# The causal mask of the third query tile moves from TensorE to the VectorE instruction that takes the maxima, in an audio tower on one core

### What does this kernel compute?

```python
def _L0_attn_ref(x, wq, bq, wk, bk, wv, bv, wo, bo):
    b, s, d = x.shape                       # 32, 376, 256
    h, hd = (N_HEADS, HEAD_DIM)             # 16, 16
    q = (x @ wq + bq).reshape(b, s, h, hd).transpose(0, 2, 1, 3)
    k = (x @ wk + bk).reshape(b, s, h, hd).transpose(0, 2, 1, 3)
    v = (x @ wv + bv).reshape(b, s, h, hd).transpose(0, 2, 1, 3)
    scores = jnp.einsum('bhqd,bhkd->bhqk', q, k) / jnp.sqrt(jnp.float32(hd))
    causal = jnp.tril(jnp.ones((s, s), dtype=bool))
    scores = jnp.where(causal, scores, -jnp.inf)
    weights = jax.nn.softmax(scores, axis=-1)
    attn = jnp.einsum('bhqk,bhkd->bhqd', weights, v)
    attn = attn.transpose(0, 2, 1, 3).reshape(b, s, d)
    return attn @ wo + bo
h = h + _L0_attn_ref(_layernorm(h, axis=-1), ...)
```

### Which lines change?

For the third tile the two mask products are gone and the score product opens its bank itself. VectorE takes these maxima with one `tensor_tensor_reduce`, which adds a mask tile `late_keys` (0 or -3e38), scales by -1, keeps the minimum in the accumulator and writes its elements to a scratch tile `masked`. `late_keys` is made once ahead of the loop. The copy of the maxima's high part becomes a `tensor_tensor` maximum of the tile with itself. The visits of several dense products, ScalarE copies, page-clearing DMA issues, reciprocals, low parts and the residual are other ones.

```diff
--- before.py
+++ after.py
@@ -118,6 +118,8 @@
 
         own_row = sb("own_row", [P, 2, P], BF16)
         causal = sb("causal", [P, 2, 4, P], BF16)
+        late_keys = sb("late_keys", [P, S])
+        masked = sb("masked", [P, 2, S])
         band = sb("band", [P, BAND])
         strip_half = sb("strip_half", [P, 2])
         minus_half = sb("minus_half", [P, NT])
@@ -185,6 +187,7 @@
         max_scores = sem("max_scores")
         max_taken = sem("max_taken")
         max_hi = sem("max_hi")
+        late_set = sem("late_set")
         max_lo = sem("max_lo")
         max_turns = sem("max_turns")
         exp_scores = sem("exp_scores")
@@ -302,6 +305,11 @@
                                           compare_op=ALU.is_ge, fill=MASKED, base=64 * h,
                                           pattern=[[0, 4], [-1, P]], channel_multiplier=1).then_inc(idents, 1)
                 eng.wait_ge(idents, 9)
+                eng.memset(late_keys[:, :], 0.0).then_inc(late_set, 1)
+                eng.wait_ge(late_set, 1)
+                eng.affine_select(out=late_keys[:, :], in_=late_keys[:, :], compare_op=ALU.is_ge, fill=MASKED,
+                                  base=2 * P, pattern=[[-1, S]], channel_multiplier=1).then_inc(late_set, 1)
+                eng.wait_ge(late_set, 2)
                 eng.memset(minus_half[:, :], -0.5)
                 eng.memset(zeros[:, :], 0.0)
 
@@ -583,7 +591,7 @@
                     w = KEYS_OF[t]
                     rows, slot = slice(64 * (g % 2), 64 * (g % 2) + 64), 4 * (g // 2) + heads[m]
                     last = eng.matmul(ps[0:T[t], m * w:(m + 1) * w], q[rows, slot, t * P:t * P + T[t]],
-                                      k[rows, slot, 0:w], start=False, stop=(m == len(heads) - 1),
+                                      k[rows, slot, 0:w], start=(t == NT - 1), stop=(m == len(heads) - 1),
                                       skip_group_check=True)
                     if m == len(heads) - 1:
                         last.then_inc(max_scores, 1)
@@ -628,7 +636,8 @@
 
                     if st.maxima:
                         open_max(st, g, u)
-                        hide_later_keys(g, u)
+                        if MAX_UNITS[u][0] < NT - 1:
+                            hide_later_keys(g, u)
                     if st.attend:
                         open_exp(st, g, u)
                     for m in range(4):
@@ -677,15 +686,15 @@
                         if n == 9 and st.front:
                             normed_T(st, 0)
                             normed_T(st, 1)
-                        if n in (13, 15) and st.front:
-                            query_key(st, "q", (13, 15).index(n), w_q)
+                        if n in (12, 15) and st.front:
+                            query_key(st, "q", (12, 15).index(n), w_q)
                         if n == 17 and st.front:
                             query_key(st, "k", 0, w_k)
                             query_key(st, "k", 1, w_k)
                         if n in (20, 22) and st.finish:
                             out_rows_(st, (20, 22).index(n))
-                        if n in (24, 27) and st.mix:
-                            conv(st, (24, 27).index(n))
+                        if n in (23, 27) and st.mix:
+                            conv(st, (23, 27).index(n))
                         if n == 27 and st.maxima:
                             values(st, 1)
                     if isinstance(st.i, int) and st.b == 0:
@@ -767,9 +776,9 @@
                             first_key_rows(st, (20, 27).index(n))
                         if st.attend:
                             exps(st, g, u)
-                        if n == 14 and st.attend:
+                        if n == 12 and st.attend:
                             clear_pages(st, x_sorted)
-                        if n == 16 and st.attend:
+                        if n == 25 and st.attend:
                             clear_pages(st, y_sorted)
                         if n == 5 and st.finish:
                             keep(st, 3, -1)
@@ -777,8 +786,8 @@
                             normalise(st)
                         if st.front and n in (9, 10):
                             take_hi(st, f"nT{n - 9}", nT[st.b % 2][0][:, n - 9, :])
-                        if n in (11, 18) and st.attend:
-                            keep(st, (11, 18).index(n), 0)
+                        if n == 18 and st.attend:
+                            keep(st, 1, 0)
                         if st.front and n == 13:
 
                             if not (isinstance(st.i, int) and st.b == -2):
@@ -787,22 +796,24 @@
                         if st.front and n in (13, 15):
                             j = (13, 15).index(n)
                             take_hi(st, f"q{j}", q_flat[0][:, j, :], bias=bias_q[:, j:j + 1])
+                        if n == 16 and st.attend:
+                            keep(st, 0, 0)
                         if st.front and n == 17:
                             for j in range(2):
                                 take_hi(st, f"k{j}", k_flat[0][:, j, :], bias=bias_k[:, j:j + 1])
-                        if st.mix and n in (25, 27):
-                            j = (25, 27).index(n)
+                        if n == 26 and st.attend:
+                            keep(st, 2, 0)
+                        if st.mix and n in (23, 27):
+                            j = (23, 27).index(n)
                             take_hi(st, f"conv{j}", mixed[0][:, j, :])
-                        if n == 25 and st.attend:
-                            keep(st, 2, 0)
                 run_steps(eng, step)
 
             @block.vector
             def _(eng):
 
 
-                HALF_1_AT = {10: (0, 1), 12: (2,), 14: (3,), 16: (4,)}
-                HALF_0_AT = {21: (0,), 23: (1, 2), 25: (3,), 26: (4,)}
+                HALF_1_AT = {10: (0,), 11: (1,), 12: (2,), 14: (3,)}
+                HALF_0_AT = {21: (0,), 22: (1,), 25: (2,), 26: (3,)}
                 HI = ["nT0", "nT1", "q0", "q1", "k0", "k1", "conv0", "conv1"]
 
                 def take_lo(st, name, dst, hi, rows=P, bias=None):
@@ -819,14 +830,22 @@
 
                 def maxima(st, g, u):
                     n = g * UNITS + u
-                    eng.wait_ge(max_scores, st.at(1, GROUPS * UNITS, n + 1))
                     t, heads = MAX_UNITS[u]
                     hf, e = g // 2, g % 2
                     w = KEYS_OF[t]
-                    src = max_bank(n)[0:T[t], 0:len(heads) * w].rearrange("q (m w) -> q m w", w=w)
                     first = 4 * e + heads[0]
                     dst = neg_max[0:T[t], t, hf, first:first + len(heads)]
-                    eng.tensor_reduce(dst, src, AX.X, ALU.max, negate=True).then_inc(max_taken, 1)
+                    if t < NT - 1:
+                        eng.wait_ge(max_scores, st.at(1, GROUPS * UNITS, n + 1))
+                        src = max_bank(n)[0:T[t], 0:len(heads) * w].rearrange("q (m w) -> q m w", w=w)
+                        eng.tensor_reduce(dst, src, AX.X, ALU.max, negate=True).then_inc(max_taken, 1)
+                    else:
+
+                        eng.wait_ge(max_taken, st.at(1, GROUPS * UNITS, n - 1))
+                        wait_alone(eng, max_scores, st.at(1, GROUPS * UNITS, n + 1), passed_dve)
+                        eng.tensor_tensor_reduce(out=masked[0:T[t], u % 2, :], in0=max_bank(n)[0:T[t], 0:w],
+                                                 in1=late_keys[0:T[t], :], scale=-1.0, scalar=-MASKED,
+                                                 op0=ALU.add, op1=ALU.min, accum_out=dst).then_inc(max_taken, 1)
 
                 def turn_maxima(st, half, shift):
 
@@ -834,7 +853,7 @@
                     whole = neg_max[:, :, half, :].rearrange("q t (c m) -> q t c m", c=2)
                     done = st.at(shift, 2, half + 1)
                     eng.wait_ge(max_taken, st.at(shift, GROUPS * UNITS, 2 * UNITS * (half + 1)))
-                    eng.tensor_copy(parts[:, :, :, 0, :], whole).then_inc(max_hi, 1)
+                    eng.tensor_tensor(parts[:, :, :, 0, :], whole, whole, ALU.max).then_inc(max_hi, 1)
                     eng.wait_ge(max_hi, done)
                     eng.tensor_tensor(parts[:, :, :, 1, :], whole, parts[:, :, :, 0, :].bitcast(F32), ALU.subtract)\
                         .then_inc(max_lo, 1)
@@ -905,36 +924,41 @@
                 def step(st):
                     for n in range(GROUPS * UNITS):
                         g, u = divmod(n, UNITS)
-                        if st.finish and n == 25:
+                        if st.finish and n == 24:
                             out_sum(st, 1)
                         if st.mix and n == 26:
                             take_lo(st, "conv0", mixed[1][:, 0, :], mixed[0][:, 0, :])
-                        if n == 19 and st.maxima:
+                        if st.maxima and n == 8:
+                            values(st, 0)
+                        if st.front and n == 18:
```

(31 more changed lines are left out.)

### Where does the old version spend its time?

The page is one execution under the profiler, slowest core; times in us unless marked ns, Lnnn a source line. Parts: engine busy times, 40 slices in busy tenths (PEclk is TensorE's granted clock), DMA queues, the critical chain, the costliest instruction groups (busy, mean ns, idle before and its releaser), DMA issues. The chain is left out here.

```text
span 1894.7 us, 49314 instructions
## 1 busy us (share of the span) xinstructions
PE 1697.7 (90%) x14609; PEld 1364.7 (72%) x14610; DVE 1433.7 (76%) x3985; ACT 977.3 (52%) x2048; POOL 1052.9 (56%) x1446
## 2 busy tenths in 40 slices
PE   4799999999999999999999998489989984988883
PEld 4677777777777777777777775367777774977783
DVE  3468989999989999899998995468788871455554
ACT  1146666666666666666766665324344422544441
POOL 3126555555555555655556565346766761466666
PEclk7679999999999999999999998579999997999997
DMA  2434555665556556555565543213333345899996
GB/s 68 71 108 136 150 140 123 163 140 146 140 128 158 141 139 142 136 154 140 131 147 144 144 128 113 83 68 102 126 109 120 109 135 156 280 330 331 322 322 221
DMA packets 226547, 291.12 MB, mean 154 GB/s; under 512 B 57142, under 2 KB 188954, under 8 KB 226458
## 3 DMA queue, kind: packets, MB, share of 16 engines
q1 hardware_dynamic: 190042, 186.14, 39.2%
q0 software_dynamic: 18048, 49.31, 7.9%
q10 hardware_dynamic: 18368, 54.64, 7.6%
HBM read 83.25 MB, written 129.69 MB: 112 GB/s over the span
## 5 line engine op out<-in xcount | busy, mean ns | idle before, releaser
L738 ACT ACTIVATE probs<-bank 128x376 f32<-128x376 f32 (+2 forms) x896 | 440.2, 528 | 280.7 <-PE bank L619 269.0
L829 DVE TENSOR_REDUCE neg_max<-bank 120x1 f32<-120x376 f32 (+2 forms) x896 | 508.7, 589 | 57.5 <-PE bank L585 53.0
L585 PE MATMUL bank<-k_rows,q_rows 64*128 64x128 f32 (+2 forms) x1536 | 410.5, 350 | 4.0 <-ACT probs L738 2.2
L619 PE MATMUL bank<-q_rows,k_rows 64*120 64x120 f32 (+2 forms) x1536 | 372.7, 338 | 3.3 <-ACT probs L738 3.1
L968 POOL TENSOR_SCALAR_AFFINE_SELECT probs<-probs 128x512 f32<-128x512 f32 (+1 forms) x384 | 231.6, 626 | 214.7 <-ACT probs L738 214.5
L602 PE MATMUL bank<-causal,own_row 56*120 56x56 bf16 (+4 forms) x1792 | 304.9, 250 | 17.6 <-DMA k_rows<-k_flat_hi 10.4
L585 PEld LDWEIGHTS bank<-k_rows,q_rows 64*128 64x128 f32 (+1 forms) x1536 | 251.2, 190 | 8.3 <-ACT probs L738 4.5
L2187 POOL DMA_INDIRECT y_got<-y_sorted,p_route x188 | 181.9, 968 | 120.5 <-issue 114.9
L602 PEld LDWEIGHTS bank<-causal,own_row 64*128 64x128 bf16 (+2 forms) x1792 | 154.9, 116 | 119.7 <-DVE neg_max L829 41.3
L1831 POOL DMA_INDIRECT x_sorted<-r_normed,route x188 | 183.2, 975 | 101.8 <-issue 50.7
L619 PEld LDWEIGHTS bank<-q_rows,k_rows 64*128 64x128 f32 (+1 forms) x1536 | 232.3, 185 | 8.2 <-ACT probs L738 5.3
(11 more groups left out here) (227 smaller groups left out, 4135.7 us busy)
## 6 DMA issues: line engine op xcount, KB each, us to landing
x_sorted<-zeros ACTq DMA_DIRECT2D x32, 816.0 KB, 3.8
y_sorted<-zeros ACTq DMA_DIRECT2D x32, 816.0 KB, 4.3
x_rows<-x_sorted SPq DMA_DIRECT2D x51, 512.0 KB
y_sorted<-p_y_rows SPq DMA_DIRECT2D x51, 512.0 KB
q_rows<-q_flat_hi SPq DMA_DIRECT2D x256, 94.0 KB
k_rows<-k_flat_hi SPq DMA_DIRECT2D x248, 94.0 KB
q_rows<-q_flat_lo SPq DMA_DIRECT2D x128, 94.0 KB
out_dram<-base SPq DMA_DIRECT2D x47, 256.0 KB
```

Source lines behind the costliest of these rows:

```text
L585: last = eng.matmul(ps[0:T[t], m * w:(m + 1) * w], q[rows, slot, t * P:t * P + T[t]], k[rows, slot, 0:w], start=False, stop=(m == len(head ...
L619: last = eng.matmul(ps[0:T[t], m * w:(m + 1) * w], k[64 * c:64 * c + 64, slot, t * P:t * P + T[t]], q[64 * c:64 * c + 64, slot, t * P:S], ...
L738: eng.activation(probs[g % 2][0:T[t], first:first + len(heads), OFF[t]:OFF[t] + w], bank_exp[n % 2][0:T[t], 0:len(heads) * w].rearrange("k ...
L829: eng.tensor_reduce(dst, src, AX.X, ALU.max, negate=True).then_inc(max_taken, 1)
```

### How long did it take before?

| | |
|---|---|
| time, median of 3 | 1894.47 us (1889.78 to 1901.06) |
| the profiled execution | 1896.44 us, span 1894.7 us |
| TensorE matmul busy | 1697.7 us (90%) |
| TensorE weight load busy | 1364.7 us (72%) |
| VectorE busy | 1433.7 us (76%) |
| GpSimd busy | 1052.9 us (56%) |
| ScalarE busy | 977.3 us (52%) |

### What happened to the run time?

The edit cost 1.2% of the run time.

The changed kernel takes 1915.49 us, median of 10 runs (1906.74 to 1926.93), beside 1893.85 us for the kernel before: a ratio of 1.0118, 95% interval 1.0092 to 1.0144. It is 1.2% slower, and outside the range that was given. The profiled execution took 1912.67 us, its span is 1910.9 us.

What follows compares the result with a forecast made beforehand. TensorE was taken to set the pace of the attention loop, busy 199.29 of 200 us, with VectorE close behind at 91%. About 50 us off TensorE, less 20 given back by VectorE, made 30 us faster, 1864 us; range 1830 to 1912.

Steps and rivals of the forecast that it cites:

- the list of what is added: Added to VectorE in the attention loop: dearer maxima, 43 us, minus 17 us for a cheaper copy; readout only in the range.
- VectorE's price: Third-tile maxima in the attention loop: 603 instead of 519 ns, 512 times, 43 us; less 17 us from the copy, net 26.
- The strongest way to the other side: Attention loop: maxima cost 0.2 us more each, VectorE needs about 33 us per batch and limits, about 1915 us; slower overall 0.20.
- TensorE's saving: Third-tile mask products and weight loads dropped in the attention loop: 0.08 to 0.13 us per unit, 512 units, 41 to 67 us.
- waits for a bank that VectorE frees: TensorE's waits in the attention loop, 38.4 us before, grow as VectorE nears saturation; VectorE expected to give back 20 us.
- The other moves: Reciprocals, low parts and residual: they change the order, not the work; a few us of smoothing.

### Why was the prediction wrong?

**The main cause.** The change made VectorE's loop body longer, 312 instructions instead of 248 for a pass over two batches, and with that body VectorE has to fetch its instructions again in every pass and starts the pass about 3 us late: from the branch back to the first instruction of the next pass it takes 3.1 to 4.4 us in all 12 cases, where it took 0.33 to 0.37 us before. This was shown from both sides. With the changed kernel's VectorE program written out without a loop, same operations in the same order, it took 1889.2 us instead of 1915.5. With 64 idle increments put into the loop body of the kernel before, 312 instructions too, that kernel took 1932.3 us instead of 1896.1. Between 220 and 1040 us the DMA queue q14, which carries instructions, moved no packet in the kernel before, 57 in the changed one and 56 in the padded one. The kernel before was not run with its own loop written out; that its 0.33 us at the branch leaves nothing to gain there is inferred. The Trainium skill, Runtime: NRT & Kernel Launch, section Instruction fetch mechanics, says that instruction memory is refilled in blocks of 256 instructions, two of which are held on most engines, and that a taken branch whose target is no longer held stalls for a fetch; the traces agree in kind, with 0.33 to 0.37 us at the branch for a body of 248 instructions and 3.0 to 5.7 us for one of 312. Two such blocks are 512 instructions, so by that rule it would also matter where in a block the body starts; no run here varied its place, or a length between 248 and 312.

**The step that failed: the list of what is added.** The prediction counted the operations that the change adds and priced each. It didn't count instructions. Each third-tile maximum brought a readout of the result and a wait with its own increment. The prediction named the readout and put its time into the range; that time was small, and what cost was the number of instructions, a term that the sum did not have. No busy time shows this: VectorE's busy time rose by 3.7 us over the whole span while the kernel lost 21.6 us.

**VectorE's price.** The prediction took 603 ns for the new maximum and so expected 26 us more work for VectorE in all. The new maximum measured 534 ns, 15 more than the reduction, and the readout of 84 ns overlaps with the next operation, so that one maximum with readout fills 0.47 us, beside 0.43 for the reduction. The copy of the maxima fell from 454 to 294 ns on average, not to the 183 that was hoped for; its median hardly moved, 168 ns before and 181 after. VectorE's busy time rose by 3.7 us in all. VectorE's work was thus not what made the kernel slower: with VectorE's loop written out, the mask change alone ran at 1897.2 us beside 1896.1 for the kernel before. It may still have held back the gain, since in that run VectorE is busy for 92.6% of the loop and TensorE waits 15.5 us for banks that it frees.

**The strongest way to the other side.** The prediction named about 1915 us if the dearer maxima filled VectorE to 33 us per batch. The time came out there by coincidence, the mechanism did not: VectorE was busy 179.2 us of a 200 us stretch, less than the 182.4 before, and about 31.3 us per batch, estimated from its busy share and the length of a pass. The prediction also took a batch as 33.3 us and VectorE's work in it as 30.4; the trace before has 34.06 and, at its busy share of 91%, 31.0.

**TensorE's saving.** 0.08 to 0.13 us per unit was forecast. Two adjacent units measured 0.54 us instead of 0.79, so 0.125 us each; over the whole program, with VectorE's loop written out, TensorE's busy time fell from 1697.7 to 1654.1 us, which is 0.085 us for each of the 512 units, or 1.4 us per batch. This step held. What was wrong is how much of it reaches the end. With VectorE's loop written out and so the fetch out of the way, the batch took about 33.5 us instead of 34.06, and the kernel gained 0.31% (interval 0.09 to 0.53%), some 7 us instead of the forecast 30. In the profiled executions TensorE's last score product starts 17.0 us earlier, and what follows takes 5.6 us longer, for which no cause was looked for. Between 220 and 1040 us TensorE stood idle for 2.8 us before and for 24.4 us in that kernel: 16.9 us are waits for the DMA that brings the maxima's rows at the start of each batch and 7.0 us waits for a bank that VectorE frees, for which the prediction had counted 20. The kernel before shows no wait for these rows there; that the mask products had hidden them is inferred. With the saving in TensorE, the chain from the second query product over 11 to 12 us of row copies, issued one after the other, to the rows of the maxima begins to set the batch; this last reading follows from the trace and wasn't tested by shortening the chain.

**The other moves.** The prediction called them changes of order and counted a few us of smoothing. One of them cost: with the clear of `y_sorted` (816 KB) back at visit 16, the changed kernel took 1900.4 us instead of 1915.5, and moved to visit 25 in the kernel before it made that kernel 0.75% slower (interval 0.52 to 0.97%). At visit 25 it fills the DMA engines as the last rows land and, in the changed kernel, shortly before VectorE fetches its instructions: in the microsecond below, just before the branch back at 627.5 us, they move 362 GB/s. Both effects overlap, so their costs, 26 and 15 us, don't add up to one sum: each was measured with the other one present.

```profile
626.00:627.00 1.00, 1.00 (x9) 0.71 (x8) 0.84 (x3) 1.00 (x3) 0.60 (x2) 1.00 1.01 362
```

The other moves helped once the mask change was in: it cost 47 us in the old order and 22 us with the new order, and with VectorE's loop written out the two orders took 1897.2 and 1889.2 us. Which of the moves did so wasn't tested. The new order alone, without the mask change, took 1903.9 us, 0.31% slower than the kernel before.

**The clock.** A part of the loss for which the prediction had no term comes behind the stops of VectorE, because TensorE then stands still too. At one boundary TensorE was busy 0.24 and 0.09 us in two microseconds, and from 630 to 631 us its granted clock is 0.50, that is 1.2 instead of 2.4 GHz. Between 220 and 1040 us the trace before has no such fall and that of the changed kernel has nine. Every second batch there, the one with a branch back, is long, 11 in all beside short ones of 33.5 us. The nine with a fall take 35.6 to 37.0 us, the two without one 34.8 and 35.0. Four of these batches had about the same time at the branch, 3.4 to 3.7 us: the two with a fall took 35.8 and 35.9 us, the two without one 34.8 and 35.0. So I estimate that the lower clock costs about 1 us of the 2.9 that a long batch with a fall loses on average. With VectorE's loop written out the clock still falls three times, after waits of 1.1 to 1.4 us for the rows of the maxima, and exactly these batches take 35.2 to 35.5 us while the others take 33.1 to 33.7. One of the falls, in windows of 1 us:

```profile
477.00:478.00 1.00, 0.58 (x4) 0.11 (x2) 0.59 (x3) 0.54 (x2) 0.63 (x1) 1.00 0.90 283
478.00:479.00 1.00, 0.18 (x4) 0.19 (x4) 1.00 (x3) 0.00 (x0) 0.00 (x0) 1.00 0.82 235
...
481.00:482.00 1.00, 1.00 (x8) 0.78 (x8) 0.00 (x0) 0.00 (x0) 0.99 (x1) 0.50 0.83 147
```

The Trainium skill, TensorE: Matmul & The Clock Gate, section on the HAM clock gate, says that a monitor of TensorE's activity sets the clock; the trace agrees, 1.00 before the stop and 0.50 after it.

### What carries over to other kernels?

Before a change adds instructions to an engine's loop, count the instructions of its body, waits and increments as well, and look at the instruction queues of the DMA view: a row for instructions (here q14) that appears inside a loop, with a wait at the first operation of each pass that no other engine explains, points to a refetch. The view can put such a wait down to another engine: in 6 of the 11 long waits of the changed kernel it names TensorE. Writing the loop out removed it here; fewer waits or readouts in the body should do the same and weren't tried. The test is to pad the old kernel to the same length. And when two engines are both near full, a saving in one is worth what the next chain leaves: here 0.5 of 1.4 us per batch, even with the fetch gone.

### What did the runs show of the hardware?

- A loop body of 248 instructions on VectorE ran between 220 and 1040 us without a fetch on q14; bodies of 312 fetched 56 to 58 packets there, about five a pass. From the branch back to the first instruction of the next pass it took 0.33 to 0.37 us with 248 and 3.0 to 5.7 us with 312, in every one of the 12 branches of each kernel. A program written out fetched 22 packets in the same time with no such stop.
- In the changed kernel that time was 3.0 to 3.7 us with the clear of 816 KB at visit 16 and 3.1 to 4.4 us with it at visit 25. That the clear lengthens the fetch isn't shown by this: with the clear at visit 16, the mask change alone had 3.6 to 5.3 us and the padded kernel 3.6 to 5.7.
- A `tensor_tensor_reduce` of 120x376 from PSUM and SBUF took 534 ns against 519 ns for the plain reduction from PSUM; its readout, 84 ns, ran beside the next operation, so that from start to start it was 0.47 against 0.43 us.
- TensorE's granted clock fell from 1.00 to 0.50 after it had been busy 0.58 and 0.18 us in two microseconds. With VectorE's loop written out, the three batches with such a fall took 35.2 to 35.5 us, the others 33.1 to 33.7; their own waits were longer too, so not all of the 2 us is the clock's.
